# Moving ternary, copy and polynomial passes between engines, and hidden pairs computed early

**Profile.** The page is one execution under the profiler, slowest core; times in us unless marked ns, Lnnn a source line. Parts: engine busy times, 40 slices in busy tenths (PEclk is TensorE's granted clock), DMA queues, the critical chain, the costliest instruction groups (busy, mean ns, idle before and its releaser), DMA issues.

```text
span 1770.0 us, 30406 instructions; the slowest of 8 cores (1763.5 to 1770.0 us)
## 1 busy us (share of the span) xinstructions
PE 1577.8 (89%) x9900; PEld 790.4 (45%) x9900; DVE 1384.6 (78%) x2038; ACT 1092.8 (62%) x1628; POOL 139.5 (8%) x190
## 2 busy tenths in 40 slices
PE   4877886999987778999659999999999999999998
PEld 2444553444455553444324444444444444444443
DVE  5845657788768877886979889888899897998960
ACT  4866455787731224446767687776877777777751
POOL 2310000011000000000000110201101011011001
PEclk9989998999999989999969999999999999999999
DMA  8965564565424665547800470743906528166163
GB/s 190 199 174 172 167 158 146 176 210 147 124 103 124 167 173 174 196 180 128 113 0 1 82 91 1 117 57 56 116 3 101 72 38 114 23 98 76 12 85 48
DMA packets 62186, 195.25 MB, mean 110 GB/s; under 512 B 7088, under 2 KB 9552, under 8 KB 56656
## 3 DMA queue, kind: packets, MB, share of 16 engines
q0 software_dynamic: 27456, 69.21, 29.1%
q1 hardware_dynamic: 34576, 124.10, 22.1%
HBM read 168.11 MB, written 77.61 MB: 139 GB/s over the span
## 4 chain that ended last, share of the span: by engine, by line
PE 55%; DVE 22%; issue 12%; ACT 5%; DMA 5%; DVEq 1%; ACTq 0%; POOL 0%; SPq 0%; POOLq 0%
PE pp L950 18%; PE pp L909 17%; PE pp L803 4%; PE pp L741 4%; PE pp L832 3%; PE pp L552 3%; DVE rs L1409 2%; DVE rs L1447 2%; DVE rs L1403 2%; DMA wr<-Wv 1%; DVE rs L1425 1%; DVE rs L1373 1%; DVE cell L1369 1%; DMA wr<-w1T 1%; ACT hx L1773 1%
## 5 line engine op out<-in xcount | busy, mean ns | idle before, releaser
L909 PE MATMUL pp<-rs,wr 128*128 128x512 bf16 x2048 | 483.5, 381 | 20.1 <-DVE rs L1491 10.9
L950 PE MATMUL pp<-wr,ag 128*128 128x512 fp8e4 x2048 | 478.2, 379 | 0.0
L909 PEld LDWEIGHTS pp<-rs,wr 128*128 128x128 fp8e4 x2048 | 198.7, 98 | 258.9 <-issue 26.9
L950 PEld LDWEIGHTS pp<-wr,ag 128*128 128x128 bf16 x2048 | 200.6, 98 | 243.0 <-issue 5.1
L1811 ACT ACTIVATE rs<-rs,cb_sb,cw_sb 128x512 f32<-128x512 f32 x256 | 194.6, 807 | 94.1 <-DVE rs L1425 94.0
L1425 DVE TENSOR_TENSOR rs<-pp,rs 128x1024 f32<-128x1024 f32 x128 | 156.7, 1224 | 87.0 <-PE pp L909 85.5
L1773 ACT ACTIVATE hx<-rs 128x512 f32<-128x512 f32 x256 | 159.1, 628 | 51.6 <-DVE rs L1409 48.0
L1409 DVE SCALAR_TENSOR_TENSOR rs<-rs,cw_sb 128x512 f32<-128x512 f32 x256 | 180.3, 746 | 0.0
L1403 DVE SCALAR_TENSOR_TENSOR rs<-rs,cw_sb 128x512 f32<-128x512 f32 x256 | 179.9, 744 | 0.0
L1744 ACT CAST ag<-rs 128x1024 bf16<-128x1024 int16 x128 | 133.1, 1047 | 70.9 <-DVE rs L1491 61.8
L1491 DVE TENSOR_TENSOR rs<-hx,pp 128x1024 int16<-128x1024 f32 x128 | 145.5, 1214 | 10.6 <-PE pp L944 10.6
(11 more groups left out here) (163 smaller groups left out, 1744.6 us busy)
## 6 DMA issues: line engine op xcount, KB each, us to landing
wr<-w1T SPq DMA_DIRECT2D x32, 1024.0 KB, 5.2
wr<-w2T SPq DMA_DIRECT2D x32, 1024.0 KB, 5.6
rs<-x SPq DMA_DIRECT2D x32, 512.0 KB, 5.8
out<-rs SPq DMA_DIRECT2D x32, 512.0 KB, 2.7
out<-x POOLq DMA_DIRECT2D x8, 2048.0 KB, 25.8
out<-bo POOLq DMA_DIRECT2D x8, 2048.0 KB, 28.5
out<-rs POOLq DMA_DIRECT2D x64, 256.0 KB, 8.2
xq_sp<-rs SPq DMA_DIRECT2D x32, 256.0 KB, 4.6
```

Of the source, the lines that this page charges most:

```text
L909: ins = pe.matmul(pb[4 + 2 * (g % 2) + j], self.w1f[:, kc * DH + hc * 128: kc * DH + hc * 128 + 128], xq[:, kc], start=(kc == 0), stop=(kc ...
L950: return pe.matmul(self.pb[bank], self.h2q[:, hc * TT + tb * 128:hc * TT + tb * 128 + 128], self.w2f[:, hc * D + half * 512: hc * D + half ...
```

**Starting point.**

| measure | us |
|---|---|
| time before, median of 3 runs (1772.44 to 1775.47) | 1772.93 |
| the profiled execution's own time | 1771.64 |
| its span, slowest of 8 cores | 1770.0 |
| TensorE (PE) busy | 1577.8 (89%) |
| VectorE (DVE) busy | 1384.6 (78%) |
| ScalarE (ACT) busy | 1092.8 (62%) |
| GpSimd (POOL) busy | 139.5 (8%) |
| matmuls of hidden blocks, 2048 of them, busy together | 483.5 |

**Task.**

```python
x = x + attention(xn) + ffn(xn)            # xn = layernorm(x)
# attention, 16 heads of 64, 64 landmarks each (means of 32 tokens of q and k)
s1 = softmax(q @ k_l.T)                    # every token against the landmarks
s2 = softmax(q_l @ k_l.T)                  # landmarks against landmarks
s3 = softmax(q_l @ k.T)                    # landmarks against every token
z  = s2.T / (col * row)
for _ in range(6):                         # inverse of s2, by iteration
    xz = s2 @ z
    z = 0.25 * z @ (13*I - xz @ (15*I - xz @ (7*I - xz)))
out = s1 @ (z @ (s3 @ v))
# ffn, hidden width 4096
h = act_quant(xn) @ weight_quant(w1).T     # weights round to -1, 0, 1 (times a scale)
h = silu(depthwise_conv1d(h, conv_w, conv_b))    # 3 taps along the tokens
y = act_quant(h) @ weight_quant(w2).T
```

**Change tried.**

- The second ternary pass goes from VectorE to ScalarE, as a Sign of the int16 values. VectorE's first pass now sits in quarters 0 and 3 of a pair; the loads and stores of the pieces wait on ScalarE's pass.
- In the third stage of the second sequence the transposed probabilities of pairs 0 to 6 are copied out of PSUM by ScalarE instead of VectorE.
- In both sequences GpSimd computes three elementwise terms of each inverse iteration that VectorE made; the scales are refolded so that ScalarE's copy of u carries a factor 3.25.
- At the end of the first FFN tile TensorE computes the first two hidden pairs of the second tile into PSUM banks 0 to 3, ahead of the transposes of the maximum. Pairs 2 and 3 go to banks 4 to 7. The interleaved second matmul of that tile starts at hidden block 7 instead of 2.
- ScalarE's sums of weight magnitudes are spread anew: two pieces fewer before the third stage of the first sequence, two more in its first stage.

```diff
@@ -34,24 +34,27 @@
 A_FROM, A_TO = 2, 30
+A_FROM1 = 7
 N_LEAD = 8
 NHP = NHC // 2
-N_ABS0 = 3
-N_ABSL = 5
-N_ABS1 = 8
-N_ABS3 = 22
+N_ABS0 = 2
+N_ABSL = 4
+N_ABS1 = 6
+N_ABS3 = 20
 NPART = 4
+POLY = [(0, 1), (2,), (3, 4), (5,), (), (), ()]
 WK_B, WQ_B = 4, 9
...
-def a_slots(hc):
-    n = A_TO - A_FROM
-    lo, hi = hc - A_FROM, hc - A_FROM + 1
-    if hc < A_FROM or hc >= A_TO:
+def a_slots(gt, hc):
+    first = A_FROM1 if gt == 1 else A_FROM
+    n = A_TO - first
+    lo, hi = hc - first, hc - first + 1
+    if hc < first or hc >= A_TO:
         return range(0)
@@ -351,7 +354,7 @@
             sp.wait_ge(S["wt_st%d" % i], 16 * (NPC - N_DIR) // 2)
-        sp.wait_ge(S["wt_dv"], 4 * NPC)
+        sp.wait_ge(S["wt_ac"], 2 * NPC)
         for i in range(2):
@@ -416,14 +419,14 @@
         else:
-            sp.wait_ge(S["wt_dv"], 2 * (k - 1))
+            sp.wait_ge(S["wt_ac"], k - 1)
         sp.dma_start(out=self.stg[k % 2], in_=self.weight_piece((k + NPC) % 32)
...
         o = (k - N_DIR) * 1024
-        sp.wait_ge(S["wt_dv"], 2 * (k + 1))
+        sp.wait_ge(S["wt_ac"], k + 1)
         sp.dma_start(out=self.w2_sp[:, o:o + 1024].rearrange(
@@ -892,27 +895,22 @@
         pb = self.pb
-        pe.wait_ge(S["wt_dv"], 4 * NPC)
+        pe.wait_ge(S["wt_ac"], 2 * NPC)
         pe.wait_ge(S["at_ev"], 2 * NSEQ * NB)
...
             pe.wait_ge(S["xq_ld"], 16 * (gt + 1))
-            for hc in range(NHC):
+            for hc in range(4 if gt == 1 else 0, NHC):
                 p, j = divmod(hc, 2)
...
                 if j == 0:
-                    if g >= 2:
+                    if gt == 1 and p in (2, 3):
+                        pe.wait_ge(S["h_ev"], g - 3)
+                    elif g >= 2:
                         pe.wait_ge(S["h_ev"], g - 1)
-                elif gt and p == 1:
+                elif gt and p == (3 if gt == 1 else 1):
                     pe.wait_ge(S["q_ti"], NHP * gt)
-                for kc in range(KC):
-                    ins = pe.matmul(pb[4 + 2 * (g % 2) + j],
-                                    self.w1f[:, kc * DH + hc * 128:
-                                             kc * DH + hc * 128 + 128],
-                                    xq[:, kc],
-                                    start=(kc == 0), stop=(kc == KC - 1))
-                if j:
-                    ins.then_inc(S["h_ps"], 1)
+                self.pe_hidden(pe, xq, gt, hc)
                 if gt == 0:
@@ -925,8 +923,14 @@
                 else:
-                    for k in a_slots(hc):
+                    for k in a_slots(gt, hc):
                         self.pe_second(pe, gt - 1, 0, k)
+            if gt == 0:
+                pe.wait_ge(S["xq_ld"], 32)
+                for hc in range(4):
+                    if hc % 2 == 0:
+                        pe.wait_ge(S["h_seam"], NHP - 2 + hc)
+                    self.pe_hidden(pe, xq, 1, hc)
             for k in range(NHC):
@@ -945,6 +949,22 @@
+    def h_bank(self, g):
+        return g - NHP if g in (NHP, NHP + 1) else 2 + g % 2
+    def pe_hidden(self, pe, xq, gt, hc):
+        p, j = divmod(hc, 2)
+        bank = 2 * self.h_bank(gt * NHP + p) + j
+        for kc in range(KC):
+            ins = pe.matmul(self.pb[bank],
+                            self.w1f[:, kc * DH + hc * 128:
+                                     kc * DH + hc * 128 + 128],
+                            xq[:, kc],
+                            start=(kc == 0), stop=(kc == KC - 1))
+        if j:
+            ins.then_inc(self.S["h_ps"], 1)
     def pe_out(self, pe, bank, half, hc, tb):
@@ -989,7 +1009,7 @@
                 pe.wait_ge(S["w2_ld"], 32)
-                pe.wait_ge(S["h_seam"], NHP)
+                pe.wait_ge(S["h_ev"], NHP + 2)
         for tb in range(NTB):
@@ -1179,24 +1199,12 @@
         last = it == ITERS - 1
-        eye = self.eye[:, None, :].broadcast_to([128, NPAIR, M])
         if part == 0:
-            if it == 0:
-                ve.wait_ge(S["w0_ev"], s + 1)
-            else:
-                ve.wait_ge(S["w_nx"], s * (ITERS - 1) + it)
-                ve.wait_ge(S["p_nx"], k)
-            ve.scalar_tensor_tensor(v3(self.pt), eye, -3.25 / 3.75, self.w_of(0),
-                                    ALU.mult, ALU.add)
-            own.inc(ve.tensor_scalar(v3(self.ps), self.w_of(0), 3.25, None,
-                                     ALU.mult))
-            own.wait()
-            own.inc(ve.tensor_scalar(self.pt, self.pt, -3.75, None, ALU.mult))
+            ve.wait_ge(S["pt_gp"], k + 1)
             ve.wait_ge(S["w2_ev"], k + 1)
-            own.wait()
             own.inc(ve.scalar_tensor_tensor(v3(self.ps), self.w_of(1), -3.75,
                                             v3(self.ps), ALU.mult, ALU.add))
-            ve.scalar_tensor_tensor(v3(self.pt), self.w_of(1), 1.75,
+            ve.scalar_tensor_tensor(v3(self.pt), self.w_of(1), 1.75 / 3.25,
                                     v3(self.pt), ALU.mult, ALU.add
@@ -1226,15 +1234,14 @@
                     self.pP[:, hs].rearrange("p (pr m) -> p pr m", pr=4),
-                    self.w34(h, 0), -0.25,
+                    self.w34(h, 0), -0.25 / 3.25,
                     self.pt[:, hs].rearrange("p (pr m) -> p pr m", pr=4),
...
-    def dve_tern(self, ve, k, part):
-        S = self.S
-        w = 1 - k // NPC
+    def tern_views(self, k):
         st = self.stg[k % 2]
@@ -1246,14 +1253,21 @@
                 "p (h c) -> p h c", h=2)
-        if part == 0:
-            ve.wait_ge(S["wt_ld%d" % (k % 2)], 16 * (k // 2 + 1))
-            ve.tensor_scalar(ti, st2, self.recw[:, w:w + 1], 1.0, ALU.mult,
-                             ALU.min).then_inc(S["wt_dv"], 1)
-        else:
-            ve.wait_ge(S["wt_dv"], 2 * k + 1)
-            ve.tensor_scalar(t8, ti, -1.0, None, ALU.max,
-                             saturate=False).then_inc(S["wt_dv"], 1)
+        return st2, ti, t8
+    def dve_tern(self, ve, k):
+        S = self.S
+        w = 1 - k // NPC
+        st2, ti, t8 = self.tern_views(k)
+        ve.wait_ge(S["wt_ld%d" % (k % 2)], 16 * (k // 2 + 1))
+        ve.tensor_scalar(ti, st2, self.recw[:, w:w + 1], 1.0, ALU.mult,
+                         ALU.min).then_inc(S["wt_dv"], 1)
+    def act_tern(self, ac, k):
+        S = self.S
+        st2, ti, t8 = self.tern_views(k)
+        ac.wait_ge(S["wt_dv"], k + 1)
+        ac.activation(t8, ti, AF.Sign, saturate=False).then_inc(S["wt_ac"], 1)
@@ -1298,15 +1312,15 @@
                                      ).then_inc(S["l3_nm"], 1)
-                if pr:
+                if pr and s == 0:
                     self.dve_third_cp(ve, s, pr - 1, n4)
...
                     hop += 1
-                if s:
-                    self.dve_tern(ve, 2 * pr + n4 // 2, n4 % 2)
+                if s and n4 % 3 == 0:
+                    self.dve_tern(ve, 2 * pr + n4 // 3)
                 if (pr, n4) in A1_STEPS:
@@ -1363,7 +1377,7 @@
                 if s:
-                    self.dve_tern(ve, NPC + i, 0)
+                    self.dve_tern(ve, NPC + i)
                 p1 = self.p1[g % 2].rearrange("p (h m) -> p h m", m=M)
@@ -1373,8 +1387,6 @@
                 ve.wait_ge(S["l_sm"], g + 1)
-                if s:
-                    self.dve_tern(ve, NPC + i, 1)
             if s == 0:
@@ -1424,7 +1436,7 @@
             self.hb[g % 2][:, :, 1:TT + 1],
-            self.pp[2 + g % 2].rearrange("p (j c) -> p j c", j=2),
+            self.pp[self.h_bank(g)].rearrange("p (j c) -> p j c", j=2),
             self.invbc[:, None, :].broadcast_to([128, 2, TT]), ALU.mult
@@ -1506,8 +1518,8 @@
             self.act_v(ac, 0, b - LAG, 1)
-            if b >= NB + LAG - N_ABS0:
-                self.act_abs(ac, b - (NB + LAG - N_ABS0))
+            if 0 <= b - NB < N_ABS0:
+                self.act_abs(ac, b - NB)
         ac.wait_ge(S["const"], 64)
@@ -1617,7 +1629,8 @@
             ac.wait_ge(S["u_ps"], k + 1)
-            ac.copy(self.u, self.pb[5]).then_inc(S["u_ev"], 1)
+            ac.activation(self.u, self.pb[5], AF.Copy, scale=3.25
+                          ).then_inc(S["u_ev"], 1)
@@ -1628,12 +1641,16 @@
             for n4 in range(4):
+                if pr and s:
+                    self.act_third_cp(ac, s, pr - 1, n4)
                 if pr >= 2:
...
                     self.act_a1(ac, s, A1_STEPS.index((pr, n4)))
+                if s and n4 == 1:
+                    self.act_tern(ac, 2 * pr)
                 if s == 0 and pr and n4 % 2 == 0:
@@ -1646,6 +1663,8 @@
                               ).then_inc(S["p3_exp"], 1)
+            if s:
+                self.act_tern(ac, 2 * pr + 1)
             if pr == 0:
@@ -1660,6 +1679,15 @@
+    def act_third_cp(self, ac, s, pr, q):
+        S = self.S
+        g = s * NPAIR + pr
+        ac.wait_ge(S["p3_tp"], 4 * g + q + 1)
+        ac.wait_ge(S["o_ps"], g)
+        ac.copy(self.p3t[:, q * 512:q * 512 + 512],
+                self.pbf[self.tp_bank(pr, q)][:, 0:512]
+                ).then_inc(S["p3_cp"], 1)
     def act_a1(self, ac, s, pr):
```

(24 more changed lines are left out.)

**Forecast.** The prediction saw time to gain where TensorE waits for VectorE, in the second sequence's third stage and the FFN. Its terms, 7 + 5 + 1 = 13 us, gave 1760 us, with 1750 to 1771 us in 8 of 10 cases.

**Outcome.** Change in run time: -1.0%.

The changed kernel takes 1754.54 us (1753.6 to 1762.54) against 1774.2 us for the kernel before on the same chips: ratio 0.9898, 95% interval 0.9865 to 0.993, so 1.0% or about 18 us faster. The time given for a kernel is the median of all its runs, while ratios and intervals leave out the slow runs, in which the cores of a die had a lower granted clock.

A forecast was written before the change was run, and what follows sets the result against it.

The forecast's parts named there:

- Second sequence's third stage: 7 us forecast: There, moving copies and second passes off VectorE was to give back 7 us, half of TensorE's waits for VectorE's copies.
- First sequence's third stage: 1 us forecast: In the first sequence, GpSimd's terms were to free a little of VectorE, giving 1 us.
- That GpSimd's terms hide: In the inverse iterations, GpSimd's terms come two hops before they are used and should hide; no separate size given.
- FFN: 5 us forecast: Four more early hidden blocks take 7.8 us out of a tile; VectorE limits part of it, so 5 us counted.
- The first stage of the second sequence, 0 forecast: The other 16 second passes lie there, where TensorE is full already, so 0 us gain.
- The way to the other side: Slower ScalarE pass lengthens a piece's buffer cycle, VectorE stalls 3 us per piece, GpSimd's terms late: 1779 us; slower 0.09.

**Why the prediction was right in direction and short in size.**

The prediction was 1760 us, 13 us off; measured were about 18 (1754.54 against 1774.2 us), inside its range of 1750 to 1771. That the total came so near is in part luck, as the errors ran both ways: the two third stages gave 6.4 us more than forecast, the FFN 2.6 less, and the stretch before the first third stage gave 3.4 us for which the sum had no term.

**Main cause.** The kernel is faster because the two third stages were held up by VectorE's in-order queue, and ternary passes, copies and polynomial terms left it: these stages fell from 133.2 to 128.3 and from 154.9 to 145.4 us. With these three parts alone the kernel took 1761.87 us, ratio 0.9932, 12 of the 18 us. The rest comes from the magnitude sums, moved away from in front of the first third stage (about 3 us), and from the early hidden pairs (2.4 us).

**Second sequence's third stage: 7 us forecast, 9.5 measured; right mechanism, sized too small.** The prediction took half of TensorE's 15.3 us wait for VectorE's copies as the gain. That wait is not a sum to be collected. With the copies alone moved, it fell to 1.9 us but TensorE waited 10.4 us for the exponentials instead, and the stage gained 3.9 us. With the ternary pass alone moved, and the copies still on VectorE, the stage gained 6.9 us. VectorE's busy time in the stage fell by 9.4 and 17.9 us in these two, so each us of it gave back 0.4. What counted most was how much work stood in VectorE's queue, not which instruction TensorE happened to wait for.

**First sequence's third stage: 1 us forecast, 4.9 measured; the term was mis-sized.** The prediction said that GpSimd's terms free a little of VectorE there, and gave no working for the 1 us. With them alone this stage fell from 133.2 to 129.2 us, 4.0 us, though only about 1.6 us of VectorE's work leaves each of six iterations: nearly half of the 9.4 us freed was time that the stage got back.

**That GpSimd's terms hide: right for the whole change, less so for the terms alone.** In the first sequence they take 4.3 us an iteration, and VectorE waited for them once, 2.1 us; in the second they take 5.0 us, and it waited once, 1.7 us. With the terms alone moved, they took 5.8 us an iteration in the second sequence's third stage on core 5, VectorE waited 3.3 to 4.6 us a core for them, and that stage gained 2.1 us. The Trainium skill's GPSIMD Engine Reference, section 4.1 Engine selection, puts two-input elementwise work at about half VectorE's speed and one-input work at roughly line rate. The trace agrees on the first (1277 ns for the two-input add, 685 to 692 ns for VectorE's two-input passes of that size). It does not on the second: the same scaling by 3.25 took 1484 ns on GpSimd and 458 on VectorE, and the measurement decides.

**FFN: 5 us forecast, 2.4 measured; the step that failed is the first tile.** The prediction counted four more hidden blocks made during TensorE's 16.2 us wait for the first tile's maximum, 7.8 us out of the second tile, and left 5 of them for VectorE's sake. The second tile gave 3.5 us: TensorE's wait for the quantized values grew from 11.0 to 13.3 us, and as forecast VectorE's scaling became a wait there (2.3 us on core 5, none before). But the sum treats the wait for the maximum as free room for the early blocks. They need the second tile's input, which is loaded only once the first tile's hidden blocks are done (issued at 857.6 us on core 5, where the last block ended at 857.5). The load took 11.5 us on core 5 instead of 5.8, so the early blocks ran past the maximum, the transposes came 4.1 us late, and the first tile gave back 3.4 us there and 1.1 us in the mean of the cores. With GpSimd's adds of the input and bias to the output held back until this load had landed, it took 4.8 us and the tile's stretch fell by 1.5 us.

**The magnitude sums: no term in the prediction's sum.** Between the kernel with the ternary passes, copies and terms moved and the whole change, the stretch up to the first sequence's third stage, that stage and the first stage behind it differ by -3.2, -1.2 and +1.4 us, 3 us less in all; nothing but the moved sums differs there.

**The first stage of the second sequence, 0 forecast:** 139.9 to 139.4 us. TensorE was full there, and some 18 us less of VectorE's work (111.9 to 93.8 us busy on core 5) bought nothing that can be told from scatter.

**The way to the other side**, a longer cycle of a piece's buffer that holds VectorE up, was a real mechanism. With the whole change VectorE waits for late pieces 5.6 to 9.8 us a core in the second sequence's third stage (3.3 to 8.3 before), and store and load of pieces are 19.5% of the stage's chain in the mean of the cores (14% before). It did not outweigh the gain. The copies, the ternary pass and the terms gained 12.9 us there one by one and 9.7 together; that this cycle is the reason is not shown. The 1779 us named for this way do not follow from its terms: eight pieces at 3 us are 24 us, which, less the 12 us of both gains, end at about 1785 us.

**What to carry to other kernels.**

A wait names the instruction that came last, not the work that made it late: on an in-order engine, price a change by the work that leaves the queue ahead of the late result, then look which wait takes over. Before work is moved into a gap, check that its own inputs arrive in that gap beside the traffic that runs there. A slower engine can be the better place for work, as ScalarE and GpSimd were here at 1.4 to 2.7 times the price, so long as its results are little waited for.

**What the runs showed of the hardware.**

- One load of 1 MB took 4.7 to 6.1 us by core with GpSimd's accumulating writes to the output held back, and 5.6 to 11.5 us beside them. The Trainium skill's page Trainium Kernel Development and Optimization, section Key Constraints, says that transfers issued from the SyncE, ScalarE and GpSimd queues run on the same 16 DMA engines and interleave; the two ranges agree with that.
- The granted clock in the second sequence's third stage was 0.91 before and 0.95 after (mean of the cores), a mixture of two levels. On core 5 before, it was 1.00 (2.4 GHz) from 627 to 647 us and 0.50 to 0.52 (1.2 GHz) from 647 to 657 us; TensorE had been busy only 1.9 of the 10 us from 642 to 652 us. TensorE's busy time in the stage, for the same matmuls, fell from 119.9 to 115.8 us in the mean of the six cores with complete records in each trace, so up to 4 of the 9.5 us may go with the clock; no run separates that from the waits. With the copies alone moved the clock stayed at 0.91 and the stage gained 3.9 us.
- ScalarE took 1912 ns for a 128x2048 pass from int16 to fp8, less than the 2.1 us that I scaled up from the 128x1024 cast, against 1224 ns on VectorE.
